# Attention and routed feed-forward kernel: last probabilities multiplied ahead of the sends, row splits ahead of x, one reciprocal a tile in the first batch, eight banks in the tail

## The diff under test

POOL multiplies batch 3's probabilities and computes its layer norm scale before the first sends of batch 0, and the remaining sends of batch 0 are spread between the splits of x. ScalarE splits the probabilities of batch 0 before x, scales the last two tiles of batch 0 after the last probabilities are split, and runs the first Silu before the last gate exponential. VectorE takes one reciprocal a tile in batch 0 and splits half of the shared weights later; its additions of epsilon go to POOL. The tail starts with eight products in eight banks.

```diff
-        SY = [bank[4], bank[7], bank[5], bank[6], bank[2], bank[3]]
+        SY = [bank[at] for at in (4, 7, 5, 6, 2, 3, 0, 1)]
...
-            def rstds(b, var, var_ready, rstd, ready):
+            def rstds(b, stat, stat_ready, var, var_made, rstd, ready):
...
-                pool.wait_ge(var_ready, b + 1)
+                pool.wait_ge(stat_ready, b + 1)
+                nc.gpsimd.tensor_scalar(var[:, g], stat[:, g, 1], EPS, 1.0, ALU.add, ALU.mult).then_inc(var_made, 1)
+                pool.wait_ge(var_made, b + 1)
                 nc.gpsimd.tensor_tensor(rstd[:, g], var[:, g], mhalf[:, :], ALU.pow).then_inc(ready, 1)
...
             def normalise(b):
-                pool.wait_ge(rinv_ready, b + 1)
+                if b >= 1:
+                    pool.wait_ge(rinv_ready, T + b)
                 for t in range(T):
                     g = b * T + t
+                    if b == 0:
+                        pool.wait_ge(rinv_ready, t + 1)
...
+            normalise(3)
+            rstds(3, stat1, stat1_ready, var1, var1_made, rstd1, rstd1_ready)
+            shifts(3)
             send_rows(0, 0, 2)
-            normalise(3)
-            rstds(3, var1, var1_ready, rstd1, rstd1_ready)
-            shifts(3)
-            x_lo(3, 0, 2)
-            send_rows(0, 2, T)
-            x_lo(3, 2, T)
-            rstds(2, var2, var2_ready, rstd2, rstd2_ready)
+            x_lo(3, 0, 3)
+            send_rows(0, 2, 3)
+            x_lo(3, 3, T)
+            send_rows(0, 3, T)
+            rstds(2, stat2, stat2_ready, var2, var2_made, rstd2, rstd2_ready)
             scale_rows(1)
             send_rows(1)
...
# ScalarE
             project_out(0, 0, 2)
             exps(0)
-            x_hi(0, 0, T)
             project_out(1, 0, 1)
             for j in range(B - 1):
                 p_out(j, 0, 2)
+                if j == 0:
+                    x_hi(0, 0, 2)
                 project_out(j + 1, 1 if j == 0 else 0, 2)
                 p_out(j, 2, T)
+                if j == 0:
+                    x_hi(0, 2, T)
...
-                x_hi(j + 1, 1, 2)
-                if j == B - 2:
-                    scale_rows(0, 2, T)
-                x_hi(j + 1, 2, T - 1)
+                x_hi(j + 1, 1, T - 1)
             p_out(B - 1, 0, T)
+            scale_rows(0, 2, T)
             x_hi(B - 1, T - 1, T)
             gate_exp(B - 3)
...
+            shared_silu(0, 1)
             gate_exp(B - 1)
-            shared_silu(0, 2)
+            shared_silu(1, 2)
...
# VectorE
-                nc.vector.tensor_tensor(var1[:, g], stat1[:, g, 1], eps[:, :], ALU.add).then_inc(var1_ready, 1)
...
-                nc.vector.tensor_tensor(var2[:, g], stat2[:, g, 1], eps[:, :], ALU.add).then_inc(var2_ready, 1)
...
+            def sum_of(t):
+                dve.wait_ge(exp_done, t + 1)
+                nc.vector.reciprocal(rinv[:, t:t + 1], rowsum[:, t:t + 1]).then_inc(rinv_ready, 1)
...
-            maxes(0)
+            maxes(0, 0, 3)
+            sum_of(0)
+            maxes(0, 3, T)
+            for t in range(1, T):
+                sum_of(t)
             ln1_stats(0, 0, 2)
-            sums(0)
-            ln1_stats(0, 2, T)
-            ln1_end(0)
             for j in range(B - 1):
 
                 p_out(j, 0, 2)
+                if j == 0:
+                    ln1_stats(0, 2, T)
+                    ln1_end(0)
...
                 if j == 0:
+                    x1(0, 0, 1)
                     ln1_stats(1, 0, T)
                     ln1_end(1)
                     gate_parts()
-                x1(j, 0, 1)
                 if j >= 1:
                     x_out(j - 1, 0, 2)
+                    x1(j, 0, 1)
...
-            w_lo(0, NC)
             x1(B - 2, 2, 3)
+            w_lo(0, 2)
             p_out(B - 1, 0, T)
             x1(B - 2, 3, T)
+            w_lo(2, NC)
             top2(B - 3)
...
+            shared_gate(0, 1)
             top2(B - 1)
-            shared_gate(0, 1)
             positions(B - 1)
...
# PE, shared_down(g)
+                if g == 6:
+                    pe.wait_ge(product_ready, HC * B)
                 if g >= len(SY):
                     pe.wait_ge(sum_ready, g + 1 - len(SY))
```

More of the change, by code:

```diff
@@ L102, in build @@
         mhalf = sb("mhalf", [P, T])
-        eps = sb("eps", [P, T])
         rstd1 = sb("rstd1", [P, G])
@@ L231, in build @@
         dve_step = sem("dve_step")
-        var1_ready, rstd1_ready, shift1_made, var2_ready, rstd2_ready = (
-            sem(n) for n in ("var1_ready", "rstd1_ready", "shift1_made", "var2_ready", "rstd2_ready"))
+        stat1_ready, var1_made, rstd1_ready, shift1_made = (
+            sem(n) for n in ("stat1_ready", "var1_made", "rstd1_ready", "shift1_made"))
+        stat2_ready, var2_made, rstd2_ready = (sem(n) for n in ("stat2_ready", "var2_made", "rstd2_ready"))
         zt_ready = sem("zt_ready")
@@ L363, in _ @@
             nc.gpsimd.memset(mhalf[:, :], -0.5).then_inc(const_made, 1)
-            nc.gpsimd.memset(eps[:, :], EPS).then_inc(const_made, 1)
             nc.gpsimd.memset(chosen[:, :, :], 0.0).then_inc(const_made, 1)
@@ L374, in _ @@
             nc.gpsimd.memset(xs_sb[:, :, :, N:ROW], 0.0).then_inc(const_made, 1)
-            pool.wait_ge(const_made, 12)
+            pool.wait_ge(const_made, 11)
             nc.gpsimd.affine_select(out=ident_f[:, :], in_=ident_f[:, :], compare_op=ALU.not_equal, fill=1.0,
@@ L451, in _ @@
             x_lo(0, 0, T)
-            rstds(0, var1, var1_ready, rstd1, rstd1_ready)
+            rstds(0, stat1, stat1_ready, var1, var1_made, rstd1, rstd1_ready)
             shifts(0)
@@ L456, in _ @@
             normalise(1)
-            rstds(1, var1, var1_ready, rstd1, rstd1_ready)
+            rstds(1, stat1, stat1_ready, var1, var1_made, rstd1, rstd1_ready)
             shifts(1)
             x_lo(1, 0, T - 1)
-            rstds(0, var2, var2_ready, rstd2, rstd2_ready)
+            rstds(0, stat2, stat2_ready, var2, var2_made, rstd2, rstd2_ready)
             x_lo(1, T - 1, T)
@@ L464, in _ @@
             normalise(2)
-            rstds(2, var1, var1_ready, rstd1, rstd1_ready)
+            rstds(2, stat1, stat1_ready, var1, var1_made, rstd1, rstd1_ready)
             shifts(2)
@@ L468, in _ @@
             scale_rows(0)
-            rstds(1, var2, var2_ready, rstd2, rstd2_ready)
+            rstds(1, stat2, stat2_ready, var2, var2_made, rstd2, rstd2_ready)
             x_lo(2, T - 1, T)
@@ L472, in _ @@
             load_experts(3, 4)
+            normalise(3)
+            rstds(3, stat1, stat1_ready, var1, var1_made, rstd1, rstd1_ready)
+            shifts(3)
             send_rows(0, 0, 2)
-            normalise(3)
-            rstds(3, var1, var1_ready, rstd1, rstd1_ready)
-            shifts(3)
-            x_lo(3, 0, 2)
-            send_rows(0, 2, T)
-            x_lo(3, 2, T)
-            rstds(2, var2, var2_ready, rstd2, rstd2_ready)
+            x_lo(3, 0, 3)
[3 more added lines that the diff above has]
+            rstds(2, stat2, stat2_ready, var2, var2_made, rstd2, rstd2_ready)
             scale_rows(1)
             send_rows(1)
-            rstds(3, var2, var2_ready, rstd2, rstd2_ready)
+            rstds(3, stat2, stat2_ready, var2, var2_made, rstd2, rstd2_ready)
             pool.wait_ge(swlo_ready, NC)
@@ L558, in scale_rows @@
                 if b == 0:
-                    act.wait_ge(const_made, 12)
+                    act.wait_ge(const_made, 11)
                 for t in range(lo, hi):
@@ L610, in _ @@
                 exps(j + 1)
-                shift_x(j, 0, 2)
+                shift_x(j, 0, 1)
+                if j >= 1:
+                    x_out(j - 1, 0, 2)
+                shift_x(j, 1, 2)
                 if j == B - 2:
@@ L614, in _ @@
                 if j >= 1:
-                    x_out(j - 1, 0, 2)
+                    x_out(j - 1, 2, T)
                 if j == B - 2:
                     scale_rows(0, 1, 2)
-                if j >= 1:
-                    x_out(j - 1, 2, T)
                 x_hi(j + 1, 0, 1)
@@ L730, in ln1_end, with maxes @@
                     ins = nc.vector.bn_aggr(stat1[:, b * T + t, :], stat6[:, 0, t, :])
[L731 to L734, removed]
-                nc.vector.tensor_tensor(var1[:, g], stat1[:, g, 1], eps[:, :], ALU.add).then_inc(var1_ready, 1)
-            def maxes(b):
-                for t in range(T):
+                ins.then_inc(stat1_ready, 1)
+            def maxes(b, lo=0, hi=T):
+                for t in range(lo, hi):
                     g = b * T + t
@@ L785, in top2 @@
                     dve.wait_ge(small_in, 32)
-                    dve.wait_ge(const_made, 12)
+                    dve.wait_ge(const_made, 11)
                 ins = nc.vector.tensor_scalar(expz[:, :, :], GB[:, 0:T * E].rearrange("p (t e) -> p t e", e=E), 1.0,
@@ L844, in x1 @@
                     step(nc.vector.bn_stats(stat6[:, 1, t, :], x_sb[:, g, :]))
[L845 to L848, removed]
```

(17 more changed lines are left out.)

## The program it belongs to

```python
# per batch of 4: x is 512 x 512, ctx is 512 x 256; 8 experts, 2 for each row
def attn(xn, ctx):
    q = ctx @ Wq.T + bq
    k = ctx @ Wk.T + bk
    return xn @ softmax(q @ k.T, axis=-1).T

def ffn(xt):                                   # all 2048 rows
    scores = sigmoid(xt @ gate.T)
    _, sel = top_k(scores + bias, 2)
    # each chosen row times its score, in bf16, through its expert
    h = silu(xb @ w1e.T) * (xb @ w3e.T)
    oe = h @ w2e.T
    # the shared expert, in float32
    hs = silu(xt @ shared_w1.T) * (xt @ shared_w3.T)
    return hs @ shared_w2.T + scatter_add(oe)

x = x + attn(layernorm(x), ctx)
x = x + ffn(layernorm(x))
```

## Baseline

| what | value |
|---|---|
| median of 3 | 259.95 us (259.54 to 260.83) |
| profiled execution: its time, its span | 260.6 us, 258.9 us |
| PE busy | 239.3 us, 92% |
| VectorE (DVE), POOL, ScalarE (ACT) busy | 172.6, 134.9, 111.7 us |
| chain that ended last | PE 27%, POOL 23%, DVE 18%, issue 13%, DMA 11% |

### One profiled run, no edit

One profiled execution on the slowest core, in us unless ns is written; L12 is line 12 of the kernel. 1 busy time (PEld: TensorE's weight loads), 2 busy tenths in 40 slices (PEclk: granted clock), 3 DMA queues, 4 the chain that ended last, 5 costly groups with the idle time before them and its releaser, 6 DMA issues.

```text
span 258.9 us, 4051 instructions
## 1 busy us (share of the span) xinstructions
PE 239.3 (92%) x1143; PEld 152.0 (59%) x1143; DVE 172.6 (67%) x445; ACT 111.7 (43%) x215; POOL 134.9 (52%) x168
## 2 busy tenths in 40 slices
PE   8889999799998697899999998999999999997994
PEld 3336775557566567666678785644444445683772
DVE  0377977987899459978457932367777676225983
ACT  2487433762488563612767122244545444210000
POOL 3069931954164986686789720045677676710000
PEclk9999999999999799999999999999999999999999
DMA  4992990497029110137939955788999982019994
GB/s 122 331 320 78 300 302 14 172 269 130 0 109 218 46 65 22 43 110 128 180 116 161 263 182 91 89 197 167 195 173 162 204 163 74 26 51 302 362 404 181
DMA packets 52100, 42.19 MB, mean 163 GB/s; under 512 B 30318, under 2 KB 42095, under 8 KB 52080
## 3 DMA queue, kind: packets, MB, share of 16 engines
q1 hardware_dynamic: 35824, 26.70, 36.0%
q0 software_dynamic: 9808, 14.95, 25.9%
q10 hardware_dynamic: 6448, 0.29, 2.2%
HBM read 29.14 MB, written 14.88 MB: 170 GB/s over the span
## 4 chain that ended last, share of the span: by engine, by line
PE 27%; POOL 23%; DVE 18%; issue 13%; DMA 11%; ACT 3%; SPq 2%; ACTq 2%; POOLq 1%; DVEq 0%
POOL rows_x L437 10%; POOL pairs_y L504 10%; DMA xt_sb<-x_t_dram 3%; PE bank L1047 3%; PE bank L1023 3%; PE bank L1248 2%; PE bank L1113 2%; DVE negmax L741 2%; DMA w_sb<-pairs_y 2%; PE bank L1114 2%; PE bank L1115 2%; DVE ptl_sb L756 2%; DVE x_sb L841 2%; PE bank L1211 2%; PE bank L1209 2%
## 5 line engine op out<-in xcount | busy, mean ns | idle before, releaser
L504 POOL DMA_INDIRECT pairs_y<-ye_sb,dest_i x39 | 39.3, 1007 | 37.6 <-DVE dest_i L961 27.2
L1248 PE MATMUL bank<-w_sb,xs_sb 128*128 x156 | 40.1, 379 | 1.0 <-DMA xs_sb<-rows_x 1.0
L437 POOL DMA_INDIRECT rows_x<-xs_sb,slot_i x32 | 32.2, 1006 | 15.0 <-issue 8.4
L1113 PE MATMUL bank<-ptl_sb,xth_sb 128*128 128x512 f32 (+1 forms) x72 | 29.1, 404 | 1.6 <-DVE x_sb L841 1.6
L966 DVE TENSOR_TENSOR he_sb<-ge_sb,bank 128x256 bf16<-128x256 f32 x39 | 16.4, 420 | 19.2 <-ACT ge_sb L672 18.3
L672 ACT ACTIVATE ge_sb<-bank 128x256 f32<-128x256 f32 x39 | 14.9, 382 | 30.2 <-PE bank L1248 26.7
L1114 PE MATMUL bank<-pth_sb,xth_sb 128*128 128x512 f32 (+1 forms) x72 | 26.7, 371 | 0.0
L1115 PE MATMUL bank<-pth_sb,xtl_sb 128*128 128x512 f32 (+1 forms) x72 | 26.7, 370 | 0.0
L1264 PE MATMUL bank<-w_sb,het_sb 128*128 x78 | 23.4, 381 | 1.4 <-DVE het_sb L971 1.4
L447 POOL TENSOR_TENSOR xtl_sb<-xt_sb,xth_sb 128x512 fp32r<-128x512 f32 x16 | 20.3, 1285 | 4.4 <-ACT xth_sb L583 4.4
L1248 PEld LDWEIGHTS bank<-w_sb,xs_sb 128*128 128x128 bf16 x156 | 13.7, 98 | 10.9 <-issue 1.9
(11 more groups left out here) (198 smaller groups left out, 548.5 us busy)
## 6 DMA issues: line engine op xcount, KB each, us to landing
x_sb<-x_dram SPq DMA_DIRECT2D x4, 1024.0 KB, 9.6
xt_sb<-x_t_dram SPq DMA_DIRECT2D x4, 1024.0 KB, 5.4
w_sb<-w_t_dram POOLq DMA_DIRECT2D x8, 512.0 KB, 8.7
w_sb<-pairs_y SPq DMA_DIRECT2D x16, 256.0 KB, 5.9
out_dram<-x_sb SPq DMA_DIRECT2D x16, 256.0 KB, 6.4
w_sb<-w_t_dram POOLq DMA_DIRECT2D x8, 256.0 KB, 9.8
rows_x<-wqk_sb SPq DMA_DIRECT2D x8, 136.0 KB, 5.0
ctxb_sb<-ctx_t_dram SPq DMA_DIRECT2D x2, 512.0 KB, 8.0
```

The lines of the kernel that those rows point to most:

```text
L437: pool.indirect_dma_start(out=rows_x, out_offset=bass.IndirectOffsetOnAxis(ap=slot_i[:, k, b * T + t:b * T + t + 1], axis=0), in_=rows_sb[ ...
L504: pool.indirect_dma_start(out=pairs_y, out_offset=bass.IndirectOffsetOnAxis(ap=dest_i[:, i:i + 1], axis=0), in_=ye_sb[:, i % YRING, :], in ...
L1113: nc.tensor.matmul(O[t % 2][:, m], xth_sb[:, c, cols], ptl_sb[:, c, m], start=(c == 0), stop=False)
L1248: mm = nc.tensor.matmul(HE[r][:, :], xet_sb[:, i % RING, c, :], w13_sb[:, bass.ds(experts[i], 1), c, :], start=(c == 0), stop=(c == NC - 1))
```

## A guess before measuring

PE, with work for 92% of the span in fixed order, was taken to bound the kernel. Routed path 2.5 us plus tail banks 1.2 gave 3.7 us saved: 256.2 us, 8 times in 10 between 253.0 and 259.3.

## Measured

| what | before | after |
|---|---|---|
| median | 260.02 us (259.54 to 260.83, 4 runs) | 251.45 us (250.94 to 252.09, 4 runs) |
| profiled execution: its time, its span | 260.6 us, 258.9 us | 252.09 us, 250.4 us |
| PE, DVE, POOL, ACT busy | 239.3, 172.6, 134.9, 111.7 us | 235.7, 168.6, 135.5, 113.7 us |

What follows compares the result with a forecast made beforehand.

Steps and rivals of the forecast that it cites:

- the wait of 2.2 us: PE's wait for the last batch's normalised probabilities; multiplied before four sends, they are ready near 79, PE asks at 84.
- 2.5 of 5.5 us: Routed-row path to the end: credited with 2.5 us of the 3.3 of probability waits plus 2.2 of VectorE's add.
- a rival path: Routed rows: batch 1's sends start at 105.73 after its ranking, later sends follow on POOL; not all 3.3 us reach the end.
- The fear that the sends of batch 0 would land too late: POOL's last batch-0 sends come later, some 2 us in landing; batch 1 may reuse their buffer only once they have landed.
- 1.1 us wait: PE's wait for the first batch's probabilities; a reciprocal for each tile starts POOL early, so it should go.
- VectorE's slow add of 2.21 us: A 128x4 add ahead of batch 1's ranking loses 2.21 us on VectorE; moving it to POOL helps the routed path.
- The feared scaling on ScalarE: ScalarE now scales two tiles of batch 0 before the gate's exponential, counted against the routed path; no separate size given.
- Two banks in the tail: Two extra banks let PE do two more products while the gathers fly: 1.2 of the 1.4 us wait for pairs.
- The way to be slower: Gate exponential between Silu calls costs two 1.28 us table loads; routed path 4 us late against 1.2 saved, near 262.5; slower 0.07.

## Review

### Why the prediction had the direction and less than half of the gain

The main cause of the measured gain, 260.0 to 251.5 us, is the place of the last batch's multiplication in POOL's order. With that one part put back behind the four sends, the changed kernel took 257.5 us: 6.1 of the 8.6 us were gone. Moved alone in the kernel before, it brought 3.3 us (256.7), and the rest of the change without it 2.5. The two together give 8.6 and not 5.8, because they act on one meeting point. The rest brings PE there earlier, and without the move PE only waits longer for the same probabilities: 3.9 us instead of 2.2.

**The probabilities would be ready near 79, before PE asks, so the wait of 2.2 us goes.** This was right in its mechanism. POOL starts at 73.78, and PE turns the probabilities with no wait.

**Only 2.5 of 5.5 us of such gains would reach the end, since the routed rows go by a path of their own.** This is the step that failed. The forecast took the ranking of batch 1, and the sends behind it, for a rival path. But that path starts from PE, at the last product of batch 2. In the kernel before, VectorE reached the ranking at 99.86, behind work on the last probabilities that ScalarE copied from 92.88, as that product ended; PE had turned the gate's exponentials, its other input, by 97.36. In the changed kernel it started at 90.44, as PE turned those exponentials, and the gate product that they come from stands right behind the last product of batch 2. So the path moved with PE: the gate product came 8.4 us earlier, the ranking 9.4, the sends of batch 1 7.9, the last routed send 8.1, and the first expert tile 7.4. With the multiplication alone put back, gate product and sends of batch 1 were both 5.0 us later again. The fear that the sends of batch 0 would land too late was nearly empty, as POOL waited 0.20 us for that landing. The credit was not all: even with the 5.5 us in full, the sum would have been 6.7 of the 8.6 us. The rest was left out of the sum or sized too small there, as told below.

**The waits were priced by their own length.** At the place itself they cost more. In the profiled execution of the kernel before, the wait of 2.2 us was followed by a granted clock of TensorE of 0.80 from 86 to 88 us and of 0.50, its lower level of 1.2 GHz, from 88 to 90; in the changed kernel it stays at 1.00. The Trainium skill, "TensorE: Matmul & The Clock Gate", section "What's actually happening", calls the slow level the default that activity lifts; the 0.50 and the 1.00 here agree. With idle matmuls put in the wait, and the probabilities as late as ever, the gate product came 1.2 us earlier. The turning was also held to POOL's pace of 0.7 us a tile, which together with the clock makes the 2.0 us by which it and the next products became shorter. Neither was in the sum. What the clock is worth at the end of the kernel is less certain: of 19 executions of the kernel before, the six with a mean clock of 1.000 had a median of 259.8 us and the other 13 one of 260.3.

**The first batch was entered with its 1.1 us wait.** The term was too small. With the first batch put back in its old order the changed kernel took 254.1 us, 2.7 more. The reordering of ScalarE and VectorE there removes more than the one wait: the second batch's products of queries and keys start at 18.85 instead of 20.36 us, although the first batch's started 0.5 later, and PE's later wait of 0.6 us for VectorE's first sum of x and attention is gone too.

**The order around the turned rows of the second layer norm was not entered at all.** The waits of PE in the kernel before held two entries for it, 1.3 and 1.1 us, and the change moves the copies of the turned rows, on ScalarE and VectorE, ahead of other work. With the old order put back the changed kernel took 254.7 us, 3.2 more. In its profiled execution 1.6 us of that were there at the gate product, and more came behind it, where the ranking of batch 1 started 3.8 us later. This is the plainest omission, as it could be read off the same list as the other waits.

**VectorE's slow add of 2.21 us would leave the ranking's path by going to POOL.** The add went, but part of the delay stayed. That add ended with POOL's subtraction beside it (both at 99.9 us). In the changed kernel another small operation, 128x32, takes 1.01 us instead of 0.19 and ends at 92.07, with POOL's subtraction at 92.01. With idle matmuls in the wait the same 128x4 add took 0.16 us ahead of POOL's subtractions and the 128x32 operation 2.78 beside them. The rows point at the neighbour, not at the operation. The feared scaling on ScalarE ahead of the gate's exponential was real too: that exponential starts 5.1 us after the gate product, and 3.0 in the kernel before.

**Two banks in the tail would save 1.2 us.** With six banks the median was 253.8 us, 2.4 more, but the intervals of the two kernels touch, and its two executions at a mean clock of 1.000 took 253.5 and 252.7. The wait for pairs grew by 1.0 us, near the term; the rest is uncertain.

**The way to be slower was two more table loads and a late routed path.** Its own terms, 4 us late against 1.2 saved, give 262.75 and not 262.5. The loads are there, 1.28 us each, and PE waits 1.0 us for the exponential behind them. The chain that ended last in the changed kernel goes through both loads and this wait, from 120.95 to 125.20, and then through PE's own work to the first expert tile. So the wait may cost something at the end; that was not tried. The routed path was not late.

The four parts, each undone alone in the changed kernel (the place of the multiplication, the first batch, the order around the turned rows, the banks), cost 6.1, 2.7, 3.2 and 2.4 us, which is 14.4 and more than the whole change brought. They are not shares of a sum: each is the price of one part being late when the others are early.

### What to carry to other kernels

Before a second path is credited with less than the first, follow it back to where it starts: if that is an instruction behind the wait that is removed, it moves along. Go through every wait of the bounding engine for which the diff changes the order of the feeding engines, and price each by its length and by what runs slower behind it. When several parts feed one meeting point, they can bring more together than the sum of what each brings alone, so a part that brings little alone, here 2.5 us, can be worth much more beside the one that clears the point.

### What the runs showed of the hardware

- In the profiled execution of the kernel before, a wait of PE of 2.2 us, followed by transposes that came as POOL delivered them, stood ahead of a granted clock of 0.80 over 2 us and 0.50 over the next 2. Nine idle matmuls in the wait kept it at 1.00. The slow stretch did not come each time: six of 19 executions of the kernel before had a mean clock of 1.000 over the span. In the tail with six banks, waits of 1.0 and 0.7 us stood in and ahead of a stretch of 5 us at 0.73, in one execution.
- Small VectorE operations with two operands in SBUF took 2.21 us (128x4), and 1.01 and 2.78 us (128x32), instead of about 0.2, and each ended within 0.06 us of the end of a two-operand subtraction on POOL. The Trainium skill, "GPSIMD Engine Reference", section "1. Specifications", has the two engines share their SBUF interfaces, with contention for VectorE instructions of two SBUF inputs. The three rows here agree; no run here isolates it.
- The last send of pairs landed 3.64 us after its issue in the kernel before, 4.30 in the changed one and 2.07 with idle matmuls in PE's wait, in one execution each. The spread is more than the 0.95 us that the last of these kernels had gained by that send, and its cause is open.
